# An LSTM on one core: transposes of x and h on VectorE, pieces of Wx copied by GpSimd

## The edit

- The tile `rows` replaces `y` and the second reading of x: it holds x with partition 32a + 16e + t' for step t' of a block, and in 32x32 squares along the free dimension, so that VectorE's transpose (by 32x32 squares) gives x with the hidden dimension on the partitions. Sixteen DMAs (PARTS) load each block of it, and sixteen store it; a contiguous run is 32 elements.
- The blocks of `rows` are shifted by four steps (LEAD is 4). `turn_x`, `turn_h` and `add_h` are VectorE's, at the steps 15, 4 and 6 of a block. TensorE transposes only at the outset.
- GpSimd copies the pieces of Wx from the tile `wx` in SBUF, and GpSimd also signals TensorE.
- `keep_h` is two copies of ScalarE instead of one.
- TensorE's loop has one level, of four steps.
- At the outset the DMAs, memsets and copies are ordered and shared out differently, and there are fewer warm-up matmuls.

The core of the diff (KEPT became BODY, both 4; U is 32, EACH is 2, NQ is 4):

```diff
+
+        rows = sb("rows", [P, NBLK + 1, NQ, NC, U])
+
+        xT = sb("xT", [P, NQ, NC, U])
+        hist = sb("hist", [P, NQ, NC, EACH, BLOCK])
+        h_rows = sb("h_rows", [P, NQ, NC, U])
+        signal = sb("signal", [1, NBLK])
+        xproj_first = sb("xproj_first", [P, FIRST, STEP])
+        xproj = [sb(f"xproj{i}", [P, BLOCK, STEP]) for i in range(3)]
+        h = sb("h", [P, NC, BODY, N])
...
+            def part(blk, i):
+
+                c, i = divmod(i, NA * EACH)
+                a, e = divmod(i, EACH)
+                t0 = LEAD + BLOCK * (blk - 1)
+                lo, hi = max(t0, 0), min(t0 + BLOCK, T)
+                p0 = U * a + BLOCK * e
+                return (c, a, e, slice(lo, hi)), rows[p0 + lo - t0:p0 + hi - t0, blk, :, c, :]
+
+            def load_rows(blk, i):
+                where, tile = part(blk, i)
+                sp.dma_start(tile, x_squares[where]).then_inc(rows_loaded[blk % 4], 16)
+
+            def store_rows(blk, i):
+                where, tile = part(blk, i)
+                sp.dma_start(out_squares[where], tile).then_inc(rows_stored, 16)
...
+            sp.dma_start(wh[:, 0, :], Wh[0:P, :]).then_inc(wh_loaded, 16)
+            sp.dma_start(x_rows[:, :], x[:, FIRST:FIRST + BLOCK, :]).then_inc(x_rows_loaded, 16)
+            sp.wait_ge(edges_set, 2)
+            for i in range(PARTS):
+                load_rows(0, i)
             for k in range(NBLK):
...
+                    sp.wait_ge(piece_done, NM + BLOCK * k + s + 1)
+                    for blk in (1, 2, 3) if k == 0 else (k + 3,):
+                        if blk <= NBLK:
+                            load_rows(blk, s)
+                    if s >= BLOCK // 2:
+                        sp.wait_ge(rows_ready, k + 1)
+                        for i in range(2):
+                            store_rows(k, 2 * s - BLOCK + i)
+            sp.wait_ge(rows_ready, NBLK + 1)
+            for i in range(PARTS):
+                store_rows(NBLK, i)
+            sp.wait_ge(rows_stored, 16 * PARTS * (NBLK + 1))
...
+            for blk in (0, NBLK):
+                nc.gpsimd.memset(rows[:, blk, :, :, :], 0.0).then_inc(edges_set, 1)
+
+            for tile in (xproj_first, *xproj):
+                nc.gpsimd.memset(tile[:, :, :], 0.0).then_inc(pads_set, 1)
+            for c in range(NC):
+                pool.wait_ge(wx_loaded[c], 16)
+            for t in range(T):
+
+                if t % NC == 0:
+                    pool.wait_ge(xproj_ready, BLOCK + t)
+                m, c = divmod(t % (NM * NC), NC)
+                copied = nc.gpsimd.tensor_copy(wx_piece[t % BODY][:, :], wx[:, c, P * m:P * (m + 1)])
+                if t % BLOCK == 0:
+                    pool.wait_ge(xT_set, min(t // BLOCK + 1, NBLK - 1))
+                    nc.gpsimd.memset(signal[:, t // BLOCK:t // BLOCK + 1], 0.0).then_inc(piece_go, 1)
+                else:
+                    copied.then_inc(piece_go, 1)
+
         @block.scalar
         def _(act):
...
             def keep_h(group):
                 for c in range(NC):
-                    act.wait_ge(h_ready[c], KEPT * (group + 1) + 1)
-                if group % TURNS == TURNS - 1:
-                    act.wait_ge(h_turned, group // TURNS + 1)
-                at = KEPT * ((group + 1) % TURNS)
-                nc.scalar.copy(hist[:, :, at:at + KEPT, :].rearrange("p c t n -> p c (t n)"),
-                               h[:, :, :, :].rearrange("p c t n -> p c (t n)")).then_inc(hist_ready, KEPT)
+                    act.wait_ge(h_ready[c], BODY * (group + 1) + 1)
+                at = (BODY * group - LEAD) % BLOCK
+                if at == 0:
+                    act.wait_ge(h_turned, (BODY * group - LEAD) // BLOCK + 1)
+                for c in range(NC):
+                    last = nc.scalar.copy(hist[:, :, c, :, at:at + BODY],
+                                          h[:, c, :, :].rearrange("p t (q e) -> p q e t", q=NQ))
+                last.then_inc(hist_ready, 1)
...
+                    seed(t + 1, late).then_inc(seeded, 1)
+            keep_h(T // BODY - 1)
...
+
+            def squares(tile):
+                return tile.rearrange("p q c i -> p (q c i)")
+
+            def turn_x(blk):
+                dve.wait_ge(rows_loaded[blk % 4], 16 * PARTS * (blk // 4 + 1))
+                nc.vector.transpose(squares(xT[:, :, :, :]), squares(rows[:, blk, :, :, :])).then_inc(xT_set, 1)
+
+            def turn_h(blk):
+                dve.wait_ge(hist_ready, BLOCK // BODY * blk + 1 if blk < NBLK else T // BODY)
+                nc.vector.transpose(squares(h_rows[:, :, :, :]), hist[:, :, :, :, :].rearrange("p q c e t -> p (q c e t)")
+                                    ).then_inc(h_turned, 1)
+
+            def add_h(blk):
+                dve.wait_ge(rows_loaded[blk % 4], 16 * PARTS * (blk // 4 + 1))
+                dve.wait_ge(h_turned, blk + 1)
+                nc.vector.tensor_tensor(squares(rows[:, blk, :, :, :]), squares(h_rows[:, :, :, :]),
+                                        squares(rows[:, blk, :, :, :]), ALU.add).then_inc(rows_ready, 1)
...
-                    nc.vector.tensor_tensor(h[:, c, t % KEPT, :], o_gate[:, c, :], tanh_c[:, c, :], ALU.mult
+                    if t % BODY == 0 and t > 0:
+
+                        dve.wait_ge(hist_ready, t // BODY)
+                    nc.vector.tensor_tensor(h[:, c, t % BODY, :], o_gate[:, c, :], tanh_c[:, c, :], ALU.mult
                                             ).then_inc(h_ready[c], 1)
...
                 for s in range(BLOCK):
                     step(BLOCK * k + s)
                     if s % NC == NC - 1:
                         m = s // NC
-                        copy_proj(NM + BLOCK * k + s + 1, m, xproj[(k + 1) % 2], BLOCK, proj_ps, 0).then_inc(xproj_ready, NC)
-                    if s == BLOCK - 1:
-                        copy_xT(k + 3)
-                    if s == 2 and k >= 1:
-                        if k == 1:
-                            dve.wait_ge(y_loaded, 16 * (NBLK + 1))
-                        add_x(k - 1)
-            add_x(NBLK - 1)
-            dve.wait_ge(h_turned, NBLK + 1)
-            nc.vector.tensor_tensor(y_last[:, :], proj_ps[0:W, 0:NC * P], y_last[:, :], ALU.add).then_inc(y_ready, 1)
+                        copy_proj(NM + BLOCK * k + s + 1, m, xproj[(k + 1) % 3], proj_ps[:, 0:P]).then_inc(xproj_ready, NC)
+                    if s == BLOCK - 1 and k + 3 <= NBLK:
+                        turn_x(k + 3)
+                    if s == 4:
+                        turn_h(k)
+                    if s == 6:
+                        add_h(k)
+            turn_h(NBLK)
+            add_h(NBLK)
...
                 c = s % NC
-                if c == 0:
-                    pe.wait_ge(xproj_ready, t + (BLOCK + s))
-                if s == 0:
-                    pe.wait_ge(xT_ready, t0 + 2 * BLOCK)
-                pe.wait_ge(piece_loaded[z], 4 * t + 16 * (s // KEPT + 1))
-                last = nc.tensor.matmul(proj_ps[:, 0:P], wx_piece[z][:, :], xT[:, c, :], start=(c == 0), stop=(c == NC - 1),
+                pe.wait_ge(piece_go, t + (s + 1))
+                last = nc.tensor.matmul(proj_ps[:, 0:P], wx_piece[s][:, :], xT[:, :, c, :], start=(c == 0), stop=(c == NC - 1),
                                         skip_group_check=True)
                 last.then_inc(piece_done, 1)
...
-            warm_up(12)
+            warm_up(6)
...
-            warm_up(4)
...
+            warm_up(3)
...
+                    if c == NC - 1 and m == NM - 1:
+                        pe.wait_ge(x_rows_loaded, 16)
+                        turn_x()
...
-            with pe.Fori(0, T, BLOCK) as t0:
-                with pe.Fori(t0, t0 + BLOCK, BODY) as t:
-                    for s in range(BODY):
-                        step(t0, t, s)
-                pe.wait_ge(hist_ready, t0 + (BLOCK - KEPT))
-                turn_h()
-                pe.wait_ge(x_rows_loaded, t0 + 2 * BLOCK)
-                turn_x()
-            for c in range(NC):
-                pe.wait_ge(h_ready[c], T + 1)
-            pe.wait_ge(xproj_ready, BLOCK * (NBLK + 1))
-            for c in range(NC):
-                last = nc.tensor.transpose(proj_ps[0:W, P * c:P * (c + 1)], h[:, c, :, :].rearrange("p t n -> p (t n)"),
-                                           ident[:, :])
-            last.then_inc(h_turned, 1)
+            pe.wait_ge(seeded, 1)
+            with pe.Fori(0, T, BODY) as t:
+                for s in range(BODY):
+                    step(t, s)
```

More of the change, by code:

```diff
@@ L15, in lstm_residual_kernel @@
     U = 32
-    NJ = P // U
+    NA = P // U
     NC = HID // P
@@ L23, in lstm_residual_kernel @@
     BODY = 4
[L24 to L28, removed]
+    W = BODY * N
+    LEAD = 4
     FIRST = BLOCK + LEAD
+    EACH = U // BLOCK
+    NQ = N // EACH
     BANKS = 6
@@ L43, in lstm_residual_kernel @@
     x_steps = x.rearrange("n t d -> t n d")
-    out_steps = out.rearrange("n t d -> t n d")
+    x_squares = x.rearrange("(q e) t (c a j) -> c a e t q j", e=EACH, c=NC, j=U)
```

(184 more changed lines are left out.)

## The program it belongs to

```python
xW = jnp.einsum('ntd,dk->ntk', x, Wx) + b      # x: (8, 256, 256), Wx: (256, 1024)
def step(carry, xw_t):
    prev_h, prev_c = carry
    a = xw_t + prev_h @ Wh                     # Wh: (256, 1024)
    i = jax.nn.sigmoid(a[:, :H])
    f = jax.nn.sigmoid(a[:, H:2 * H])
    o = jax.nn.sigmoid(a[:, 2 * H:3 * H])
    g = jnp.tanh(a[:, 3 * H:])
    next_c = f * prev_c + i * g
    next_h = o * jnp.tanh(next_c)
    return ((next_h, next_c), next_h)
out = x + hs                                   # (8, 256, 256)
```

## Baseline

| what | before |
|---|---|
| median of 3 runs | 502.72 us |
| the profiled execution | 503.71 us, span 501.9 us |
| granted clock of TensorE, mean | 0.983 |
| PE busy | 484.4 us (97%), 33419 instructions |
| VectorE (DVE) busy | 306.3 us (61%) |
| ScalarE (ACT) busy | 355.3 us (71%) |
| GpSimd (POOL) busy | 0.7 us, 6 instructions |
| chain that ended last | PE 89%, ACT 5%, issue 2% |
| granted clock 0 to 10, 10 to 20, 20 to 30 us | 1.00, 0.83, 0.52 |
| HBM read | 23.31 MB |

### Its profile

One profiled execution on the slowest core, in us unless ns is written; L12 is line 12 of the kernel. 1 busy time (PEld: TensorE's weight loads), 2 busy tenths in 40 slices (PEclk: granted clock), 3 DMA queues, 4 the chain that ended last, 5 costly groups with the idle time before them and its releaser, 6 DMA issues.

```text
span 501.9 us, 72823 instructions
## 1 busy us (share of the span) xinstructions
PE 484.4 (97%) x33419; PEld 423.1 (84%) x33419; DVE 306.3 (61%) x1733; ACT 355.3 (71%) x2625; POOL 0.7 (0%) x6
## 2 busy tenths in 40 slices
PE   7789999999999999999999999999999999999996
PEld 7678888888888888888888888888888888888885
DVE  3446666666666566666666666666666666666665
ACT  1357777776777777776777777777777777777774
POOL 0000000000000000000000000000000000000000
PEclk9769999999999999999999999999999999999999
DMA  8311111211111121111111111121111112111110
GB/s 271 116 40 36 44 44 37 58 38 44 48 48 48 32 58 38 48 48 43 47 38 47 46 44 48 39 56 38 43 48 47 47 33 57 37 46 48 42 47 23
DMA packets 44679, 25.82 MB, mean 51 GB/s; under 512 B 4972, under 2 KB 44124, under 8 KB 44636
## 3 DMA queue, kind: packets, MB, share of 16 engines
q1 hardware_dynamic: 44204, 23.85, 16.8%
q10 hardware_dynamic: 432, 1.57, 0.9%
HBM read 23.31 MB, written 2.10 MB: 51 GB/s over the span
## 4 chain that ended last, share of the span: by engine, by line
PE 89%; ACT 5%; issue 2%; DVE 1%; DMA 1%; SPq 0%; DVEq 0%
PE gates_ps L366 66%; PE proj_ps L403 20%; ACT scan L232 2%; DMA x_lead<-in_x_dram 1%; ACT f_gate L228 1%; DVE h L291 1%; ACT o_gate L236 1%; PE gates_ps L435 1%; ACT tanh_c L240 1%; PE turn_ps L353 1%; PE turn_ps L358 1%; ACT gates_ps L212 1%; DVE xproj L266 0%; PE gates_ps L409 0%; PE proj_ps L435 0%
## 5 line engine op out<-in xcount | busy, mean ns | idle before, releaser
L366 PEld LDWEIGHTS gates_ps<-h,wh 128*32 128x32 f32 x32768 | 327.2, 110 | 52.2 <-DVE h L291 35.8
L366 PE MATMUL gates_ps<-h,wh 128*32 128x32 f32 (+1 forms) x32768 | 355.8, 193 | 6.9 <-issue 3.2
L228 ACT ACTIVATE f_gate<-gates_ps 128x8 f32<-128x8 f32 x512 | 91.0, 178 | 107.0 <-PE gates_ps L366 105.5
L282 DVE TENSOR_TENSOR scan<-f_gate,states 128x8 f32<-128x8 f32 x512 | 81.7, 160 | 118.4 <-ACT f_gate L228 118.4
L403 PE MATMUL proj_ps<-xT,wx_piece 128*128 128x128 f32 x512 | 124.8, 326 | 2.0
L286 DVE TENSOR_TENSOR_SCAN states<-scan 128x24 f32<-128x24 f32 x512 | 106.4, 208 | 29.9 <-ACT scan L232 0.9
L240 ACT ACTIVATE tanh_c<-states 128x8 f32<-128x8 f32 x512 | 108.7, 212 | 0.1
L291 DVE TENSOR_TENSOR h<-o_gate,tanh_c 128x8 f32<-128x8 f32 x512 | 85.9, 168 | 31.9
L212 ACT COPY gates_ps<-xproj 128x48 f32<-128x48 f32 x508 | 101.5, 200 | 0.0
L232 ACT ACTIVATE scan<-gates_ps 128x16 f32<-128x16 f32 x512 | 98.7, 193 | 3.9
L403 PEld LDWEIGHTS proj_ps<-xT,wx_piece 128*128 128x128 f32 x512 | 76.8, 189 | 16.7 <-issue 0.8
(11 more groups left out here) (45 smaller groups left out, 32.3 us busy)
## 6 DMA issues: line engine op xcount, KB each, us to landing
wx_piece<-in_L_cond_Wx_dram SPq DMA_DIRECT2D x256, 64.0 KB, 1.9
y<-in_x_dram SPq DMA_DIRECT2D x15, 128.0 KB
out_dram<-y SPq DMA_DIRECT2D x15, 128.0 KB
x_rows<-in_x_dram SPq DMA_DIRECT2D x14, 128.0 KB
wx<-in_L_cond_Wx_dram ACTq DMA_DIRECT2D x2, 512.0 KB, 4.1
wh<-in_L_cond_Wh_dram ACTq DMA_DIRECT2D x1, 512.0 KB, 6.5
wh<-in_L_cond_Wh_dram SPq DMA_DIRECT2D x1, 512.0 KB, 6.8
x_rows<-in_x_dram SPq DMA_DIRECT2D x3, 112.0 KB
```

What stands on the lines that cost most here:

```text
L228: nc.scalar.activation(f_gate[:, c:c + 1, :], preact(t, 2 * c, 1), ACT.Sigmoid).then_inc(f_ready[c], 1)
L282: nc.vector.tensor_tensor(scan_add(c)[:, 2, :], f_gate[:, c, :], c_of(c), ALU.mult).then_inc(scan_ready[c], 1)
L366: last = nc.tensor.matmul(gates_ps[cols * j:cols * (j + 1), bank, at:at + N * (z1 - z0)], wh[:, c, col:col + cols], h[:, c, z0:z1, :].rear ...
```

## Expected

The prediction took TensorE and the recurrence through VectorE as equally long, without slack. Its sum was 502.7 - 8.8 + 21 + 2 = 517 us, with 498 to 548 us in 8 of 10 cases.

## Measured

Run time went up by 3.2%.

The changed kernel takes 519.76 us (median of 4 runs, 518.34 to 520.61) against 502.54 us before; the ratio is 1.0323 (1.0292 to 1.0353). It is 17.2 us slower. The profiled execution has 520.61 us and a span of 518.8 us.

The account below looks back on a forecast made before the run.

Parts of the forecast that it names:

- No slack on either side of a step: In each loop step of about 1.8 us, TensorE and the recurrence end together, so delaying VectorE's first product delays the step.
- Fourteen stalls of 1.5 us, 21 us: At fourteen block ends, the late last load of rows makes VectorE's first product 1.5 us late: 21 us added.
- The idle time may lower TensorE's clock: Risk at block ends: the idle 1.5 us may lower TensorE's granted clock; no size given.
- The transposes off TensorE are worth 8.8 us: At each block's end, two pairs of transposes and 0.11 us of issue go: 0.55 us, 8.8 us over 16 blocks.
- ScalarE's second copy and GpSimd's copies, 2 us: ScalarE's second copy per four steps and GpSimd's copies, run while VectorE's products are due, add 2 us together.
- a copy holds up VectorE: Risk in each step: GpSimd's copies may hold up VectorE and make the time worse; no separate size given.
- Outset and end cancel at about 1 us each: Fewer warm-up matmuls and shared copies at the outset may give 1 us; sixteen stores at the end may take as much.

## Looking back

### Why the prediction was right, and which of its terms were not

The forecast was 517 us and slower; measured were 519.8 us. The main cause is the one forecast: the last of a block's sixteen loads of x is issued only when the block's last projection is done, VectorE works in order, and its transpose of x must wait for that load before it can make the next step's first product. With the same loads issued two per step in the first half of each block, and nothing else changed, the kernel took 498.6 us instead of 519.8. The late issue is 21.1 us, more than the whole loss of 17.2 us; 14.6 us of it came about as forecast, and 6.6 us in the first block, where the queue itself fell behind.

- *No slack on either side of a step.* This held. TensorE's work in a step is 1.37 + 0.42 = 1.79 us and a step takes 1.80; and where VectorE's first product came 2.08 us after the step's start instead of 0.82, that step took 3.01 us, 1.2 us longer, so nearly all of the delay came through.
- *Fourteen stalls of 1.5 us, 21 us.* The sum was right by luck, the parts were not. I had taken 1.9 us for the landing and it was 1.6, and thirteen stalls cost 1.12 us each: with only the first block's loads moved the kernel still took 513.2 us, against 498.6 with all of them moved. The fourteenth, at the end of the first block, cost 6.6 us. There SP had five DMAs per step to issue in the block's second half, at 0.3 to 0.46 us each 2.0 us per step of 1.8, and fell behind; VectorE waited 4.1 us. I had not priced the issue of a DMA at all.
- *The idle time may lower TensorE's clock.* I had named this as a risk and it happened once, not fourteen times. After the 4.1 us wait the granted clock was 0.50, the lower of the two levels, from 58 to 64 us; around a stall of one microsecond (236 to 248 us) it stayed 1.00.
- *The transposes off TensorE are worth 8.8 us.* The direction was right, the term too small. A block went from 29.51 us to 29.00 once the loads came early, which is 8.2 us in sixteen blocks. But without GpSimd's copies a block took 28.76 us, 0.75 us less than before, 12 us in sixteen blocks, and the copies take almost 4 of it back. That the 12 us are TensorE's freed time (the transposes, their waits and the outer loop) is my reading; no run separates them. They are net of two things that no run separates either: ScalarE's second copy, and VectorE's copies of the projection out of PSUM, which take 451 ns instead of 350 in the changed kernel and which the forecast left out.
- *ScalarE's second copy and GpSimd's copies, 2 us.* GpSimd's alone are 3.7 us (498.6 us with them, 494.95 with all but four left out). The term was under-sized, and the reason is the one I had put among the risks: a copy holds up VectorE. With the copies VectorE's 512 scans are busy 3.3 us longer than without (109.5 against 106.2 us), most of the 3.7. With each piece copied twice, its products rose from 158 to 191 ns in the mean and the kernel by 14.4 us. The Trainium skill states a mechanism for this in "SBUF — State Buffer", section "SBUF: two separate sides": VectorE and GpSimd share a pair of SBUF ports, and a VectorE operation with two SBUF inputs and a GpSimd operation that reads SBUF exclude each other for a whole instruction. The traces agree in part: a step's second product, 0.14 us alone, took 0.28 us beside a copy of 0.29 us, and a scan of 0.21 us took 0.29; but a step's first product took 0.17 us beside a copy as it does alone, so the exclusion is not seen wherever the two overlap. ScalarE's second copy was not tried by itself.
- *Outset and end cancel at about 1 us each.* This term failed at the end. Sixteen stores of 6 KB, issued by one queue after the last addition, made the end 7.9 us long instead of 3.0, 4.9 us more. With eight of them on ScalarE's queue the end was 4.8 us long. The loop now starts at 16.60 us instead of 18.79, but its first steps wait, one of them 2.18 us for something that the profile does not show. About a microsecond of the gain is left as a remainder: the other terms, -12, +3.7 and +4.9, make -3.4, and the kernel with early loads against the kernel before shows -4.4 (0.87% of 503.4 us, which the kernel before took beside it). The traces do not pin it closer: the first block's transposes of x start at 54.2 us before, and at 53.2 and at 51.7 us in two kernels that load x early in that block.

Together: 21.1 us for the late loads, 4.9 us at the end, 3.7 us for GpSimd's copies, less 12 us for TensorE and 1 us at the outset, 16.7 us against 17.2 measured. As the outset is what the other terms left over, this sum shows no more than that the runs fit together. That the forecast came within 3 us is in part luck: the 4.9 us at the end was missed and GpSimd's copies priced too low, and the larger gain, 12 us in place of 8.8, made up for most of it.

The Trainium skill says in "DMA: Bandwidth & Descriptors", section "Rules for kernel authors", that spreading DMAs over several issuing engines gives no bandwidth and saves only the issuing sequencer's time. Here that time was the matter, at the end and in the first block, and the 3.1 us by which the end became shorter with a second queue agree with it.

### What to carry to other kernels

A load that is paced by the consumer's own progress must have its last part issued at least one landing (here 1.6 us) and one issue per DMA still queued (here 0.3 to 0.46 us) before its reader; an engine that works in order turns a late load into a stall of everything behind it, however little the load moves. Where a large transfer is cut into many small ones, count the issues per step and at the very end, not the bytes: HBM reads fell from 23.31 to 4.50 MB here, and the kernel was slower all the same. Work that is moved to an idle engine still has to be placed in time where it does not lengthen the critical engine's instructions: GpSimd was 15% busy, and its copies cost 3.7 us once and 14.4 us more when doubled.

### What the runs showed of the hardware that was not expected

- The issue of a DMA on the SP queue is not free: 0.3 to 0.46 us for one of 2 or 8 KB in runs of 128 bytes, so five of them, 2.0 us, are longer than a step of 1.8 us.
- The second copy by GpSimd in a step cost four times what the first did (14.4 against 3.7 us), though both take 0.29 us. Where they fell, one copy lengthened VectorE's scans (512 of them by 3.3 us) and left its products as they were; with two the products took 16.9 us more.
- TensorE's granted clock went from 1.00 to 0.50 after a wait of 4 us in the midst of full work, and stayed there for some 6 us of nearly full work before it rose; after waits of about 1 us it did not fall.
